# Result turns of a graph-attention kernel: pairs of blocks staggered over three slots, part of the work moved to ScalarE

### What is the reference?

```python
# x: 6250 rows of 256; 100,000 edges sorted by destination; 8 heads of 32
def transformer_conv(x, src, dst, edge_attr, p, heads, d):
    q, k, v = (x @ p[W] + p[b] for each of q, k, v)
    e = edge_attr @ p['We']
    alpha = einsum('ehd,ehd->eh', q[dst], k[src] + e) / sqrt(d)
    w = softmax of alpha over the edges of one destination
    out = segment_sum(w[:, :, None] * (v[src] + e), dst)
    xr = x @ p['Wskip'] + p['bskip']
    beta = sigmoid(concatenate([out, xr, out - xr]) @ p['Wbeta'])
    return beta * xr + (1.0 - beta) * out

h = layernorm(x)
h = transformer_conv(h, ..., p1); h = transformer_conv(h, ..., p2); h = transformer_conv(h, ..., p2)
x = x + h
# then a mixture of 8 experts: each row goes to its best expert, at most 977 rows each
x = x + gate * relu(layernorm(x) @ w1[e] + b1[e]) @ w2[e] + b2[e]   # in outline
```

### What was edited?

In the result turns VectorE now works in slots: slot p does the sums of pair p, the blend of pair p-1 and the takes of pair p-2. The product sums of the gate and the scaling of the sums by 1 - beta go to ScalarE, which runs them ahead of the copies of the transposes. The last epilogue changes in the same way, and there ScalarE also writes the normalised rows. The zero fills of the expert slots, so far issued by GpSimd at the start of the first turn, are issued by ScalarE, half of them at the start of each result turn. Some weight vectors are loaded before the last sums are done. The first turn's code is only split into functions.

```diff
-        FILLS = 4
+        FILLS = 8
+        FILL = SLOT_ROWS // FILLS
...
+            def next_vectors(phase):
+                sp.dma_start(we_next[:, :], a["we"][ds(phase, 1), :].to_broadcast([P, D])).then_inc(s["w_in"], 16)
+                for i in range(2):
+                    sp.dma_start(wb_next[:, i, :], a["wbeta"][ds(phase * 3 + (i + 1), 1), :].to_broadcast([P, D])
+                                 ).then_inc(s["w_in"], 16)
...
+                sp.wait_ge(s["acc_done"], l + 1)
+                held(sp)
                 turn(l + 1)
                 rows_of(l + 1, skip_rows, 0)
             edges(LAYERS - 1)
             epilogue_weights(LAYERS - 1)
+            sp.wait_ge(s["acc_done"], LAYERS)
             for c in range(2):
                 sp.dma_start(gw[:, c, :], a["gate_w"][c * P:(c + 1) * P, :]).then_inc(s["gate_in"], 16)
             sp.dma_start(gb_bc, a["gate_b"].to_broadcast([P, EXPERTS])).then_inc(s["gate_in"], 16)
...
 
-            pool.wait_ge(s["zt_ready"], 1)
-            FR_ = SLOT_ROWS // FILLS
-            for i in range(FILLS):
-                for at, n in ((0, D), (D, D + 2)):
-                    pool.dma_start(by_part[:, i * FR_:(i + 1) * FR_, at:at + n],
-                                   zt[:, 0:n].unsqueeze(1).to_broadcast([P, FR_, n])).then_inc(s["zero_st"], 16)
             turn(0)
-            pool.wait_ge(s["zero_st"], FILLS * 32)
-            pool.wait_ge(s["nowhere_set"], 1)
-            pool.dma_start(by_part[:, :, AT_TOK:AT_TOK + 1],
-                           nowhere[:, :].bitcast(F32).unsqueeze(1).to_broadcast([P, SLOT_ROWS, 1]),
-                           allow_slow_non_contiguous=True).then_inc(s["nowhere_st"], 16)
...
-            def mixing(it):
+            def z_of(it, r, rows_in):
+
                 act.wait_ge(s["z_ready"], it + 1)
-                act.activation(ez[:, :], zc[:, :], ACT.Exp, scale=-1.0).then_inc(s["z_exp"], 1)
+                for n in range(2):
+                    act.activation(tw[:, n, :], tw[:, n, :], ACT.Copy, accum_out=zr[:, n:n + 1]).then_inc(s["z_sum"], 1)
+                act.wait_ge(s["z_sum"], it * 2 + 2)
+                act.wait_ge(xr_in[r], rows_in)
+                for n in range(2):
+                    last = act.activation(ez[:, n:n + 1], zr[:, n:n + 1], ACT.Exp, bias=xr[:, r, n, 0:1], scale=-1.0)
+                last.then_inc(s["z_exp"], 1)
+
+            def scaled_sums(it, own):
+
+                act.wait_ge(s["beta_ready"], it + 1)
+                for n in range(2):
+                    last = act.activation(t2[:, n, :], own[:, n, :], ACT.Identity, scale=omb[:, n:n + 1])
+                last.then_inc(s["u_done"], 1)
+
+            def turned(gi, n):
+                act.wait_ge(s["tr_done"], gi + 1 + 2 * EU)
+                act.wait_ge(s["mm_done"], gi + 1)
+                act.activation(hT[:, n, :, :].rearrange("p c t -> p (c t)"), (psG, psT)[n][:, 0:D],
+                               ACT.Copy).then_inc(s["hT_done"], 1)
+
+            def result_turn(l):
+                for i in range(FILLS // 2):
+                    at_row = (l * (FILLS // 2) + i) * FILL
+                    for at, n in ((0, D), (D, D + 2)):
+                        act.dma_start(by_part[:, ds(at_row, FILL), at:at + n],
+                                      zt[:, 0:n].unsqueeze(1).to_broadcast([P, FILL, n])).then_inc(s["zero_st"], 16)
+
+                def old_turned(m, r):
+                    for n in range(2):
+                        turned(((l + 1) * PAIRS + m * EU + r) * 2 + n, n)
+
+                def round_(m, first):
+                    for r in range(EU):
+                        if r:
+                            scaled_sums(l * PAIRS + m * EU + r - 1, ov_of[r - 1])
+                        elif not first:
+                            scaled_sums(l * PAIRS + (m - 1) * EU + EU - 1, ov_of[EU - 1])
+                        z_of(l * PAIRS + m * EU + r, r, ((l + 1) * LOOPS + m + 1) * 16)
+                        if r:
+                            old_turned(m, r - 1)
+                        elif not first:
+                            old_turned(m - 1, EU - 1)
+
+                round_(0, True)
+                with act.Fori(1, LOOPS) as m:
+                    round_(m, False)
+                scaled_sums(l * PAIRS + PAIRS - 1, ov_of[EU - 1])
+                old_turned(LOOPS - 1, EU - 1)
 
...
             turn(0, lambda m, r: deviations(m * EU + r))
             with act.Fori(0, LAYERS - 1) as l:
                 edges(l)
-                turn(l + 1, lambda m, r: mixing(l * PAIRS + m * EU + r))
+                result_turn(l)
             edges(LAYERS - 1)
 
+            act.wait_ge(s["zero_st"], FILLS * 32)
+            act.wait_ge(s["nowhere_set"], 1)
+            act.dma_start(by_part[:, :, AT_TOK:AT_TOK + 1],
+                          nowhere[:, :].bitcast(F32).unsqueeze(1).to_broadcast([P, SLOT_ROWS, 1]),
+                          allow_slow_non_contiguous=True).then_inc(s["nowhere_st"], 16)
             for p in range(PAIRS + 2):
                 q = p - 1
                 if 0 <= q < PAIRS:
+                    scaled_sums((LAYERS - 1) * PAIRS + q, ovs[q % 2])
+                if p < PAIRS:
+                    z_of((LAYERS - 1) * PAIRS + p, p % EU, (LAYERS * LOOPS + p // EU + 1) * 16)
+                if 0 <= q < PAIRS:
+                    at = q % EU * 2
+                    x2 = rows2[:, q // EU % 2, at:at + 2, D:2 * D]
+                    y = rows2[:, q // EU % 2, at:at + 2, 0:D]
                     deviations(PAIRS + q)
+                    act.wait_ge(s["ln_ready"], q + 1)
                     for n in range(2):
-                        gi = (LAYERS * PAIRS + q) * 2 + n
-                        act.wait_ge(s["tr_done"], gi + 1 + 2 * EU)
-                        act.wait_ge(s["mm_done"], gi + 1)
-                        act.activation(hT[:, n, :, :].rearrange("p c t -> p (c t)"), (psG, psT)[n][:, 0:D],
-                                       ACT.Copy).then_inc(s["hT_done"], 1)
-                if p < PAIRS:
-                    mixing((LAYERS - 1) * PAIRS + p)
+                        last = act.activation(y[:, n, :], x2[:, n, :], ACT.Identity, bias=nmr[:, n:n + 1],
+                                              scale=rstd[:, n:n + 1])
+                    last.then_inc(s["h_ready"], 1)
+                    for n in range(2):
+                        turned((LAYERS * PAIRS + q) * 2 + n, n)
                 if p % EU == 1 and p > EU:
                     act.wait_ge(s["lm_ready"], p // EU)
...
+            def take(phase, m, r, n):
+
+                it = phase * PAIRS + m * EU + r
+                dve.wait_ge(s["mm_done"], it * 2 + n + 1 + 2)
+                dve.tensor_tensor(kvb[:, r, n, :], psQ[:, 2 * n, :], bias_bc[:, 0:2 * D], ALU.add)
+                dve.tensor_tensor(qxb[:, r, n, :, 0:D], psQ[:, 2 * n + 1, :].rearrange("p (t w) -> p t w", t=2),
+                                  bias_bc[:, 2 * D:].rearrange("p (t w) -> p t w", t=2), ALU.add)
+                dve.tensor_tensor(qxb[:, r, n, 0, D:], (psA, psB)[n][:, 0:HEADS + 1], wx[:, 2, :], ALU.add
+                                  ).then_inc(s["ev_done"], 1)
+
+            def taken(phase, m, r):
+                dve.wait_ge(s["ev_done"], (phase * PAIRS + m * EU + r) * 2 + 2 + 2)
+                dve.sem_inc(s["pout"], 1)
+
+            def stored(phase, m, r, first):
+
+                if not first:
+                    dve.wait_ge(pst[r], phase * STORED + m * 32)
...
+            def result_turn(l):
+
+                def slot(m, r):
+                    const = isinstance(m, int)
+                    new = not const or m < LOOPS
+                    mq, rq = (m, r - 1) if r else (m - 1, EU - 1)
+                    mt, rt_ = (m, r - 2) if r > 1 else (m - 1, r + EU - 2)
+                    old = not const or (mq >= 0 and mq < LOOPS)
+                    out_ = not const or mt >= 0
+                    p, q = l * PAIRS + m * EU + r, l * PAIRS + mq * EU + rq
+                    ova, ovb = ov_of[r], ov_of[rq]
+                    ea.at(p)
+                    eb.at(q)
+                    if new:
+                        two = acc[:, ds((m * EU + r) * 2, 2), :, :]
+                        ea.inc(dve.tensor_scalar(den[:, :, :], two[:, :, :, HD], 1e-16, None, ALU.add))
+                    if out_:
+                        stored(l + 1, mt, rt_, const and mt == 0)
+                        take(l + 1, mt, rt_, 0)
+                    if new:
+                        ea.wait()
+                        ea.inc(dve.reciprocal(rden[:, :, :], den[:, :, :]))
+                    if old:
+                        dve.wait_ge(s["z_exp"], q + 1)
+                        eb.inc(dve.tensor_scalar(zb[:, :], ez[:, :], 1.0, None, ALU.add))
+                    if new:
+                        ea.wait()
+                        ea.inc(dve.tensor_tensor(tew[:, :, :], two[:, :, :, HD + 1], rden[:, :, :], ALU.mult))
+                    if old:
+                        eb.wait()
```

(172 more changed lines are left out.)

17 lines of the change are left out of this document (1 added, 16 removed).

### Where does the old version spend its time?

How to read it: one execution, slowest core, us unless ns; L and a number is a source line. 1 busy time by engine, 2 the same in 40 slices (tenths; PEclk the granted TensorE clock), 3 DMA queues, 4 the chain that set the end, 5 groups by cost and what they waited for, 6 DMA issues and landing times.

```text
span 5272.2 us, 109698 instructions
## 1 busy us (share of the span) xinstructions
PE 4584.4 (87%) x21815; PEld 3451.7 (65%) x21816; DVE 4190.1 (79%) x9994; ACT 2531.2 (48%) x6986; POOL 2824.1 (54%) x2940
## 2 busy tenths in 40 slices
PE   1979999999988889999999979799999999325998
PEld 1447777777774477777777744677777777224676
DVE  2549999999978789999999878799999999674344
ACT  0116666666650156666666510566666666332221
POOL 1127777777751177777777611677777776012111
PEclk9989999999999989999999989999999999557999
DMA  7458888888854388888888733788888887333321
GB/s 169 143 149 252 253 251 250 248 252 250 254 178 143 131 252 251 250 252 248 249 253 253 217 130 131 241 252 250 251 252 255 252 249 241 97 106 112 99 79 43
DMA packets 564106, 1079.10 MB, mean 205 GB/s; under 512 B 115447, under 2 KB 355891, under 8 KB 564016
## 3 DMA queue, kind: packets, MB, share of 16 engines
q0 software_dynamic: 246160, 805.26, 48.7%
q1 hardware_dynamic: 317856, 272.91, 17.5%
HBM read 957.81 MB, written 124.42 MB: 205 GB/s over the span
## 4 chain that ended last, share of the span: by engine, by line
DVE 31%; PE 31%; issue 21%; POOL 6%; DMA 6%; DVEq 2%; ACT 1%; SPq 1%; POOLq 0%; ACTq 0%
DVE s_W L1467 9%; PE psA L1078 8%; PE psQ L1022 6%; POOL s_ring L796 6%; PE psQ L994 5%; PE psQ L571 4%; DMA s_ring<-kv_dram,s_idxb 3%; PE psA L585 2%; PE psT L585 2%; DVE s_prod L1387 2%; DVE s_prod L1393 1%; DVE psA L1480 1%; DVE s_M L1444 1%; DVE s_F L1442 1%; DVE s_ring L1342 1%
## 5 line engine op out<-in xcount | busy, mean ns | idle before, releaser
L796 POOL DMA_INDIRECT s_ring<-kv_dram,s_idxb x2640 | 2565.6, 972 | 973.7 <-issue 791.9
L1078 PE MATMUL psA<-s_W,s_G 128*128 128x272 f32 x5280 | 1492.6, 408 | 100.5 <-DVE psA L1480 95.4
L1022 PE MATMUL psQ<-s_qring,s_OH 128*128 128x264 f32 x5280 | 1461.2, 402 | 57.6 <-DVE s_prod L1393 26.1
L1022 PEld LDWEIGHTS psQ<-s_qring,s_OH 128*128 128x128 f32 x5280 | 946.1, 193 | 210.4 <-issue 54.0
L1078 PEld LDWEIGHTS psA<-s_W,s_G 128*128 128x128 f32 x5280 | 905.2, 191 | 244.4 <-issue 139.7
L1387 DVE TENSOR_TENSOR s_prod<-psQ,s_ring 128x1024 f32<-128x1024 f32 x660 | 804.1, 1218 | 280.6 <-PE psQ L1022 128.7
L1467 DVE TENSOR_TENSOR s_W<-s_ring,s_PP 128x256 f32<-128x256 f32 x2640 | 944.7, 420 | 34.0 <-PE psA L1078 12.1
L853 ACT ACTIVATE s_G<-s_iota_r,s_ndl 128x128 f32<-128x128 f32 x2640 | 877.0, 391 | 10.7 <-PE psA L1002 10.7
L1402 DVE TENSOR_REDUCE s_alpha<-s_prod 128x32 f32<-128x1056 f32 x660 | 826.9, 1253 | 23.6
L906 ACT ACTIVATE s_acc<-psA x1320 | 518.4, 393 | 575.8 <-PE psA L1065 548.6
L868 ACT ACTIVATE s_OH<-psG 128x512 f32<-128x512 f32 x660 | 394.7, 598 | 610.2 <-PE psG L1011 604.0
(11 more groups left out here) (251 smaller groups left out, 4212.1 us busy)
## 6 DMA issues: line engine op xcount, KB each, us to landing
s_qring<-qx_dram SPq DMA_DIRECT2D x1320, 132.0 KB
s_ring<-kv_dram,s_idxb POOLq DMA_INDIRECT x2640
qx_dram<-s_ring POOLq DMA_DIRECT2D x75, 521.0 KB, 4.4
kv_dram<-s_ring POOLq DMA_DIRECT2D x75, 512.0 KB, 3.2
s_G<-qx_dram SPq DMA_DIRECT2D x75, 257.0 KB, 2.8
s_ring<-slots_dram SPq DMA_DIRECT2D x8, 2056.0 KB, 8.6
s_res<-res_dram SPq DMA_DIRECT2D x165, 64.5 KB
slots_dram<-s_zt POOLq DMA_DIRECT2D x4, 2064.0 KB, 27.4
```

The source lines that it names most:

```text
L796: pool.indirect_dma_start(kv[:, an.r, t, :], None, kv_dram, bass.IndirectOffsetOnAxis(ap=idxb[:, an.r, t:t + 1], axis=0)).then_inc(kv_in[a ...
L1022: last = pe.matmul(psQ[:, j, 0:QW], OH[:, j, :], qring[:, 2 * x.i + h, :], start=True, stop=True)
L1078: last = pe.matmul(here, G[:, q.r, q.i * J + j, :], W[:, q.half, j, :, :].rearrange("p h w -> p (h w)"), start=False, stop=True, skip_grou ...
```

### How fast was the old version?

| | before |
|---|---|
| time, median of 3 | 5267.0 us (5263.78 to 5281.55) |
| the profiled execution | 5273.96 us, its span 5272.2 us |
| TensorE busy | 4584.4 us (87%) |
| VectorE busy | 4190.1 us (79%) |
| ScalarE busy | 2531.2 us (48%) |
| GpSimd busy | 2824.1 us (54%) |
| TensorE's granted clock, 1660 to 1780 us (first result turn) | 1.00 |
| TensorE's granted clock, 4520 to 4760 us (last epilogue) | 0.50 |
| DMA engines' busy share, 60 to 130 us (setup, with the slot fills) | 0.81 |

### What was expected?

VectorE and TensorE together were taken to bound result turns at 8.98 us a pair; +235 us there, less 30 in setup and 10 in the last epilogue, gave about +195 to +210: 5475 us, range 5385 to 5680.

### Did it help?

Slower: a run takes 5.5% more time than it did.

The changed kernel takes 5560.87 us (median of 4, 5556.82 to 5562.43) where the kernel before takes 5269.79 us on the same chip: a ratio of 1.0548, 95% interval 1.0528 to 1.0568, so 5.5% or 291 us slower. The profiled spans are 5558.3 and 5272.2 us.

| stage | before, us | after, us | difference |
|---|---|---|---|
| setup, to the first transposes | 128.2 | 69.2 | -59.0 |
| first turn and first edge stage | 1447.6 | 1440.1 | -7.5 |
| first result turn (last sum to the next edge stage) | 254.2 | 413.2 | +159.0 |
| second edge stage | 1214.0 | 1213.0 | -1.0 |
| second result turn | 253.7 | 411.7 | +158.0 |

What follows compares the result with a forecast made beforehand.

Steps and rivals of the forecast that it cites:

- The main cause: Result turns: blend of pair p-1 follows takes of pair p-2, so the whole chain stands between two sets of products.
- The chain between two sets of products: Result turns: about 5.9 us beside 7.75 of products and 0.3 hand-off, 13.9 us a pair; +235 us over 24 pairs, two turns.
- The clock: Result turns: a granted clock of 0.50 throughout would double products, about 5860 us; a partial drop was within the range.
- ScalarE's share: Result turns: two row sums and two exponentials with hand-offs, about 1.5 us in the chain, estimated from 0.38 us copies.
- The setup's gain: Setup: 42.0 us wait for small loads sharing DMA engines with slot fills; without fills, an estimated 30 us less.
- The weight loads that now come earlier: Result turns: the gain of earlier weight loads is eaten by the fills that now open each turn.
- the last epilogue 10 us less: Last epilogue: three VectorE passes per pair fewer, but the square root's wait now uncovered; 10 us less.

### Why was the prediction right, and where its terms were off?

The main cause, as forecast: in a result turn the blend that makes a pair's `hin` was put behind the take of the preceding pair's products, on an engine that works strictly in order. The take needs those products finished, and the next products need `hin`. So VectorE's take, sum and blend, TensorE's transposes and ScalarE's row sums and copies stand one behind the other between two sets of products that before had only the transposes and their copy between them. With the takes put back behind the blend, and every other part of the change kept, the kernel took 5238.27 us, 0.9955 of the kernel before where the changed kernel takes 1.0548, and a pair 8.92 us instead of 15.36. That run also clears the work moved to ScalarE of being the cause, since it kept all of it. The Trainium skill, "PSUM — Partial Sum Buffer", section "Engine vs sequencer instructions", states that the queues of ScalarE and VectorE are strict FIFO; the trace agrees, with TensorE's 2.93 us of waiting for a blend whose other inputs were there before the second block's take (ScalarE's scaled sums end at 1708.7 us, the take starts at 1708.9).

Point by point:

- The chain between two sets of products was summed to 13.9 us a pair, 4.9 more than before, so 235 us for 48 pairs. A pair took 15.36 us on average, against 9.26 before (first to last transposes, over 24 intervals). With TensorE kept busy by extra products in its wait, a pair took 13.24 us: that is the chain at a granted clock of 1.00, about 191 us more than before over 48 pairs. So the mechanism is right and the chain was summed some 44 us too long: from the end of one set of products to the start of the next it is 5.16 us (1708.90 to 1714.06), where 5.9 and a hand-off of 0.3 were forecast.
- The clock was named as a risk only within the range, and not in the sum. That was the mis-sized term: the granted clock averaged 0.77 in the turns, the first block's products took 5.39 or 6.5 us in turn instead of 3.67 (those of the second block 3.68 as before), and filling the wait with unused products brought the clock to 1.00 and 100 us back (5450.25 us, 1.0358 of the kernel before). TensorE had stood still for 2.93 us and, behind its transposes, for another 1.13 us before the slow products. That the forecast came as near as it did is in part luck: the chain's 44 us too many hid some of the clock's 100. The Trainium skill, "TensorE: Matmul & The Clock Gate", section "What's actually happening", states that idling halves TensorE's clock and that sustained work restores it; both directions are seen here.
- ScalarE's share, the row sums and exponentials ahead of the copies of the transposes, was priced at about 1.5 us a pair. With the copies put ahead of them the kernel took 5458.19 us (1.0369 of the kernel before, 94 us less than changed). The products then started 0.99 us after the transposes instead of 2.23, so the term was 1.24 us a pair, some 60 us in all; the rest came with the granted clock, which rose to 0.86 in one window of the turn and 0.91 in another.
- The setup's gain was put at 30 us and was 59: the wait of 42.0 us for small loads fell to 1.7, and the loads of the first rows came sooner too. The fills, moved alone, brought the first transposes from 128.2 to 66.9 us.
- The weight loads that now come earlier were said to be eaten up by the fills. It was worse: ScalarE issues eight fills for 27 us ahead of its first row sum, so the first transposes come 32.6 us after the last sum instead of 21.4. Moved alone, the fills cost each result turn 14 us and gained 19.4 us in all.
- For the last epilogue 10 us less were forecast: VectorE loses three passes per pair, less something for the root's wait. The stage grew by 35.3 us, and with the old epilogue put back it took 314.8 us (the kernel 5527.37), so its own change cost 31 of these. The step that failed counted VectorE's busy time, which did fall by 32.5 us over the stage (214.7 to 182.2), where the chain counts. Two waits together grew by more. ScalarE loads its function table as often as before, but where VectorE then waited only for the exponential (53.3 us in all, 0.3 for the root), now both loads of most pairs, 1.28 us each, stand between its product and its reciprocal, and it waits 69.0 us for the root. And VectorE takes the routing products of one pair ahead of the blend of the next, the pattern of the result turns again: 40.6 us of waiting instead of 3.0. With the root left out, so that no table is loaded, the kernel took 5498.70 us and the stage 282.6, so the loads cost the stage 63 us (345.7 less 282.6) in the profiled execution and the kernel some 51 us by the medians; the wait for the routing products stayed at 40.2 us. Taking those products behind the blend was not tried, and neither was the stage before without its loads, so how much of the growth is each wait's is not shown. The Trainium skill, "ScalarE: Activation LUTs", section "What ACT_TABLE_LOAD costs", gives about 1283 ns for a load, as the 1.28 us of the trace, and 1380 ns more for a drain; here the load starts 0.02 us after the exponentials end and the root 1.29 us after the load does, so that drain isn't seen.

In sum, 208 us more were forecast and 291 measured: the turns (317 instead of 235) and the last epilogue (+35 instead of -10) cost more, and the setup gave twice what was forecast. Of the turns' 317 us the chain is about 191, the clock about 100, and the fills' later start, 11 us in each turn, most of the rest.

### What carries over to other kernels?

When work is staggered over more slots, look for the one result that another engine needs next and keep it ahead of anything that waits for that engine: here the same instructions in another order were worth 312 us. A balance by busy time says nothing on that; walk once around the loop of hand-offs and add up what stands between two of the bounding engine's bursts. If that loop lets TensorE stand still, add what the lower clock does to the burst behind it.

### What did the runs show of the hardware that had not been expected?

- Filling TensorE's wait of 2.9 us per pair with unused products made the changed kernel 100 us faster: keeping TensorE busy for nothing returned 2.1 us a pair, with the granted clock at 1.00 instead of 0.77.
- ScalarE's row sums bring an instruction of their own: in the changed kernel, 34 reads of the accumulator at 186 ns between 1600 and 1860 us, behind 34 activations of 408 ns.
- Eight zero fills held ScalarE's queue for 27.13 us in the changed kernel and 28.78 us where they were moved alone; in that time it does nothing else.
